# A transformer decoder layer on one core: one tile's gate product moved ahead of another's down product, fewer clock-keeping matmuls before the last transposes, and one small scale computed between six scatter stores

## The chip, the cores and the metric

The kernel runs on one core of a Trainium2 chip. The metric is the device time in microseconds (us) of that core; the time of a kernel is the median of its runs. The engines are PE (matrix products; PEld is its weight load), DVE (vector), ACT (scalar, activation functions), POOL (the general-purpose engine) and SP (which here only issues DMAs). Every engine takes its instructions strictly in the order in which they are written and waits on semaphores.

## The reference

The input x has shape 4 x 256 x 256 in float32, 1024 rows of 256 in all. One decoder layer is computed:

```
x = x + attn(layernorm(x))            # 16 query heads, 4 key/value heads of 16; the sequence has 4 positions
x = x + cross(layernorm(x), ctx)      # softmax(query key^T) of the context mixes the 256 channels of x
x = x + ffn(layernorm(x))             # LN3 below

ffn:  qx, sx, sc = quantise rows to fp8 (row maximum / 448)
      g, u = qx @ fp8(w_gate)^T, qx @ fp8(w_up)^T        # 704 wide
      t = silu(g) * u
      qt = quantise t in the same way (its own row maxima), reordered by down_reorder_index
      y = qt @ fp8(w_down)^T
```

Weights are rounded to fp8 with a scale for each row as well. The two reorderings of the inner dimension are taken into the order in which the rows of the transposed down weights are stored: they are scattered by index to a buffer in DRAM (`down_rows`) and read back in order.

## The kernel before, in words

The 1024 rows are eight tiles of 128 (`NT` = 8), four for each half of the batch (`SEQ` = 4: tiles 0 to 3 are half 0, 4 to 7 half 1). Attention, cross attention and LN3 go half by half. Then the feed-forward part goes tile by tile, as a pipeline over all the engines whose order on each engine is written out by hand. For tile n the steps are:

- PE `gate(n)` (L565, the line that `gate` and `up` share), 4 matmuls of 352 columns into PSUM banks 0 and 1, after `g1_ready` says that `scale_gate(n - 1)` has emptied them;
- DVE `scale_gate(n)` (L1197) multiplies by the weight scales and so frees the banks; ACT `silu(n)` (L888), which uses `z_scale` of the half; POOL `scale_silu(n)` (L426);
- PE `up(n)` (L565), 4 matmuls into banks 2 and 3, after tile n - 1's `activations`;
- DVE `activations(n)` (L1207, writes `t_sb`), `t_maximum` (L1214), `t_scales` (L1219), `t_inverse` (L1224); ACT `t_over_scale` (L787, L784); DVE `sum_t` (L1230) and `difference_t` (L1239), which give the rounded `qt`;
- PE `activations_T(n)` (L604), 6 transposes of `qt`; ACT `t_T(n)` (L784) copies them to `qtT`;
- PE `down(n)` (L619), 6 matmuls of 256 columns; DVE `scale_down(n)` (L1248, writes `o1`), POOL `add_output(n)` (L431), SP stores the tile.

On DVE an iteration of the loop takes, in this order: `activations(n)`, `t_maximum(n)`, `scale_gate(n + 2)` for n from 3 on, `t_scales(n)`, `sum_t(n - 1)`, `t_inverse(n)`, `difference_t(n - 1)`, in iteration 2 `scale_gate(4)`, and `scale_down(n - 2)`. On PE iteration n takes `up(n + 1)`, from n = 3 on `gate(n + 3)`, `activations_T(n - 1)` and `down(n - 1)`. Iteration 2 also has the quantised rows of half 1 transposed (`rounded_T`), and then

```
gate(SEQ)
activations_T(n - 1)      # tile 1
down(n - 1)               # tile 1
gate(SEQ + 1)             # tile 5
```

The last two tiles are split so that the end is short: `qt` of tile 7 is written in two halves, and each is transposed into a bank of its own. Ahead of `activations_T(6)` and again ahead of `activations_T(7)` PE runs `keep_busy(WARM_UP_LAST, 0)`, three float32 matmuls of a block of ones with the identity (L627), whose result nobody reads. Then come `down(6)` and `down(7)`, `scale_down` of both, `last_output` and the store. `WARM_UP_FFN` is not used.

On POOL the order ahead of the feed-forward part is: `inverse_deviation_2(0, 0)` and `(0, 1)` (L353, L355), `file_down_rows()` with six indirect DMAs (L407), one for each block of 128 rows of the transposed down weights, `inverse_deviation_3(0)` with four small operations on 128x4 elements (L361, L364, L366, L368; the last writes `z_scale` of half 0), then a wait for the weight scales, and `scale_silu(0)`. SP waits for all six stores, and then reads the rows back into `qwdT` (L299, L300); `down(0)` is the first to wait for that.

Of the kernel before, what the change touches and what calls it, by code (L numbers as in the profile page):

```python
# [5 lines left out]
def decoder_layer_kernel(nc, x, ctx_feat, w_qkv, w_proj, w_q, b_q, w_k, b_k,  # L6
# [23 lines left out]
    FT = -(-FF // P)  # L30
# [6 lines left out]
    UP_FIRST = P - FLAST  # L37
    FH = FF // 2
    EPS = 1e-5
    WARM_UP_START, WARM_UP_FFN, WARM_UP_LAST = 8, 6, 3  # L40
    FP8_MAX = 448.0
    SCALE = HD ** -0.5

# [13 lines left out]
    with es:  # L57
# [3 lines left out]
        def sem(name):  # L61
            return es.enter_context(nc.semaphore(name))
# [109 lines left out]
        def front_count(n, k=0):  # L172

            return k + 1 if n == 0 else n + 2
# [19 lines left out]
        def like_psum(ap, lo, hi):  # L194
# [13 lines left out]
        wqkv_in, wproj_in, wx_in, ctx_in, idx_in, out_written = (  # L208
            sem(n) for n in ("wqkv_in", "wproj_in", "wx_in", "ctx_in", "idx_in",
                             "out_written"))  # L210
# [102 lines left out]
        def _(gp):  # L313
# [35 lines left out]
            def inverse_deviation_2(h, u):  # L349

                sl = slice(h * SEQ + 2 * u, h * SEQ + 2 * u + 2)
                gp.wait_ge(var_ready[0], h * SEQ + 2 * u + 2)
                gp.tensor_scalar(veps[:, 1, sl], row_var[:, 0, sl], VAR_UNIT, EPS, ALU.mult, ALU.add).then_inc(veps2_ready, 1)  # L353
                gp.wait_ge(veps2_ready, 2 * h + u + 1)
                gp.tensor_tensor(rstd[:, 1, sl], veps[:, 1, sl], neg_half[:, 0:2], ALU.pow).then_inc(rstd2_ready, 1)  # L355

            def inverse_deviation_3(h):

                sl = slice(h * SEQ, (h + 1) * SEQ)
                gp.wait_ge(var_ready[1], (h + 1) * SEQ)  # L360
                gp.tensor_scalar(veps[:, 2, sl], row_var[:, 1, sl], VAR_UNIT * HID ** 2, EPS * HID ** 2,  # L361
                                 ALU.mult, ALU.add).then_inc(veps3_ready, 1)
                gp.wait_ge(z_inv_ready, h + 1)
                gp.tensor_scalar(z_negstep[:, sl], z_step[:, sl], -1.0, 1.0, ALU.mult, ALU.mult).then_inc(rstd3_ready, 1)  # L364
                gp.wait_ge(veps3_ready, h + 1)
                gp.tensor_tensor(rstd[:, 2, sl], veps[:, 2, sl], neg_half[:, :], ALU.pow).then_inc(rstd3_ready, 1)  # L366
                gp.wait_ge(rstd3_ready, 2 * h + 2)
                gp.tensor_tensor(z_scale[:, sl], z_negstep[:, sl], rstd[:, 2, sl], ALU.mult).then_inc(z_scale_ready, 1)  # L368
# [28 lines left out]
                    gp.tensor_scalar(wgu_sb[:, i, :], wgu_sb[:, i, :], w_inv[:, i:i + 1], 1.0,  # L397
                                     ALU.mult, ALU.mult).then_inc(w_val_ready, 1)

            def file_down_rows():  # L400

                gp.wait_ge(idx_in, 32)
                for t in range(FT):
                    if t % 3 == 0:
                        gp.wait_ge(qwT_out, t // 3 + 1)
                    n = P if t < FT - 1 else FLAST
                    gp.indirect_dma_start(  # L407
                        qwdT_dram, bass.IndirectOffsetOnAxis(ap=idx_sb[0:n, t:t + 1], axis=0),
                        qwdT_file[0:n, t, :], None,
                    ).then_inc(qwdT_stored, 16)  # L410
# [3 lines left out]
            over_scale(1)  # L414
            inverse_deviation_2(0, 0)
            inverse_deviation_2(0, 1)
            file_down_rows()
            inverse_deviation_3(0)

            def scale_silu(n):  # L420

                if n >= 3:
                    gp.wait_ge(qt_ready, n - 2)
                for k, (lo, hi) in enumerate(front_passes(n)):
                    gp.wait_ge(silu_done, front_count(n, k))
                    gp.tensor_tensor(sg[:, n % 2, lo:hi], sg[:, n % 2, lo:hi], wsb_gu[:, 1, lo:hi],  # L426
                                     ALU.mult).then_inc(sg_scaled, 1)
# [26 lines left out]
        def _(pe):  # L454
# [95 lines left out]
            def rounded_T(h, part, b):  # L550

                pe.wait_ge(qx_ready, 2 * h + part + 1)
                bb = bank[b][:, :].bitcast(BF16)
                k = 0
                for j in ((0,), (1, 2, 3))[part]:
                    for c in range(KC):
                        last = pe.transpose(bb[:, k * P:(k + 1) * P],
                                            qx[:, h * SEQ + j, c * P:(c + 1) * P], identb[:, :])
                        k += 1
                last.then_inc(qxT_ps, 1)  # L560

            def gate_or_up(n, a, k):

                for c in range(KC):
                    last = pe.matmul(bank[FFN_BANKS[a][k]][:, 0:FH], qxT[:, n, c, :],  # L565
                                     qguT[:, c, a, k * FH:(k + 1) * FH],
                                     start=(c == 0), stop=(c == KC - 1))
                return last

            def gate(n):  # L570
                for k in range(2):
                    if n == 0:
                        pe.wait_ge(qxT_out, 1)
                        pe.wait_ge(qwT_out, 4)
                    else:
                        pe.wait_ge(g1_ready, front_count(n - 1, k))
                        if n == 1:
                            pe.wait_ge(qxT_out, 2)
                        if n == SEQ:
                            pe.wait_ge(qxT_out, 3)  # L580
                        if n == SEQ + 1:
                            pe.wait_ge(qxT_out, 4)
                    gate_or_up(n, 0, k).then_inc(gate_ps, 1)

            def up(n):
                if n == 0:
                    pe.wait_ge(qxT_out, 2)
                    pe.wait_ge(qwT_out, 6)
                for k in range(2):
                    if n >= 1:  # L590
                        pe.wait_ge(t_ready, front_count(n - 1, k))
                    gate_or_up(n, 1, k).then_inc(up_ps, 1)

            def activations_T(n):
                if 1 <= n < NT - 1:
                    pe.wait_ge(qtT_out, n)
                if n == NT - 1:
                    pe.wait_ge(g1_ready, front_count(NT - 1))

                for k, (lo, hi, b) in enumerate(qt_parts(n)):  # L600
                    pe.wait_ge(qt_ready, n + k + 1)
                    bb = bank[b][:, :].bitcast(BF16)
                    for t in range(lo, hi):
                        last = pe.transpose(bb[:, t * P:(t + 1) * P], qt[:, n % 2, t * P:(t + 1) * P], identb[:, :])  # L604
                    last.then_inc(qtT_ps, 1)

            def down(n):
                pe.wait_ge(qtT_out, n + 1)
                if n == 0:
                    pe.wait_ge(qwdT_in, 32)  # L610
                b = LAST_DOWN_BANKS.get(n, DOWN_BANK)
                if n == NT - 2:
                    pe.wait_ge(t_ready, front_count(NT - 1))
                elif 1 <= n < NT - 2:
                    pe.wait_ge(o1_ready, n)
                for t in range(FT):
                    if n == NT - 1 and t == FT // 2:
                        pe.wait_ge(qtT_out, n + 2)
                    last = pe.matmul(bank[b][:, 0:HID], qtT[:, n % 2, t, :], qwdT[:, t, :],  # L619
                                     start=(t == 0), stop=(t == FT - 1))  # L620
                last.then_inc(down_ps, 1)

            def keep_busy(count, b):


                for _ in range(count):
                    pe.matmul(bank[b][:, 0:P], ones[:, :], ident[:, :], start=True, stop=True)  # L627
# [123 lines left out]
            for n in range(1, NT):  # L751
                if 1 < n < NT - 1:
                    up(n + 1)
                if SEQ - 1 <= n and n + 3 < NT:
                    gate(n + 3)
                if n + 2 == SEQ:
                    rounded_T(1, 0, QX_BANKS[1][0])
                    rounded_T(1, 1, QX_BANKS[1][1])
                    gate(SEQ)
                if n == NT - 1:  # L760
                    keep_busy(WARM_UP_LAST, 0)
                activations_T(n - 1)
                if n == NT - 1:
                    keep_busy(WARM_UP_LAST, 0)
                    activations_T(n)
                down(n - 1)
                if n + 2 == SEQ:
                    gate(SEQ + 1)
            down(NT - 1)


# [570 lines left out]
```

## Time and profile before

| what | us |
|---|---|
| median of the runs (lowest, highest) | 116.17 (116.11, 116.31) |
| the profiled execution | 117.06 |
| its span, from the first to the last instruction | 115.2 |
| mean granted TensorE clock in it | 0.867 of full speed |

The profile is that of one execution. Its own time is 117.06 us, 1.86 us more than its span, and 0.89 us more than the median of the runs. The granted clock is a share of 2.4 GHz: a 1.00 in a row of windows is 2.4 GHz and a 0.50 is 1.2 GHz. The times of single instructions and waits in the rows below are from this execution, in us from the start of the span.

### The profile page before, as it was taken

How to read it: one execution, taken by the hardware profiler on the slowest of the kernel's cores; microseconds unless marked ns; L12 is line 12 of the kernel's file. 1: busy time of each engine (PE TensorE's matmuls, PEld its weight loads, DVE VectorE, ACT ScalarE, POOL GpSimd, SP SyncE). 2: the span in 40 equal slices, each digit the busy share in tenths (PEclk: the TensorE clock that was granted, in tenths of full speed). 3: DMA queues.
4: the chain of work that ended last, by engine and by line, in shares of the span. 5: the costliest groups of instructions: out<-in, count | busy, mean ns of one | idle time of the engine just before them, and what ended most of it. 6: DMA issues, size and time to landing. Idle time of an engine off the chain costs nothing.

```text
span 115.2 us, 1679 instructions
## 1 busy us (share of the span) xinstructions
PE 89.8 (78%) x509; PEld 65.8 (57%) x509; DVE 99.2 (86%) x193; ACT 80.7 (70%) x179; POOL 59.6 (52%) x89
## 2 busy tenths in 40 slices
PE   3954999999999998999759992463779466496980
PEld 3834658478986876899538770322343333154960
DVE  0359699999999999999986989999958999999942
ACT  3117977788199879789968898891944785956730
POOL 7056894006912986777878923508143816513040
PEclk9999999999999999999999999655555997555589
DMA  3899980000000007011130000000001010002012
GB/s 74 244 388 336 273 257 0 0 6 0 0 3 3 0 2 275 29 46 46 33 117 10 6 0 0 0 0 0 0 0 46 3 46 25 26 3 91 0 46 91
DMA packets 8403, 7.26 MB, mean 63 GB/s; under 512 B 1565, under 2 KB 7786, under 8 KB 8394
## 3 DMA queue, kind: packets, MB, share of 16 engines
q1 hardware_dynamic: 7466, 6.79, 18.9%
q0 software_dynamic: 192, 0.36, 0.9%
q10 hardware_dynamic: 736, 0.00, 0.4%
q8 instruction: 4, 0.07, 0.2%
q14 instruction: 5, 0.04, 0.1%
HBM read 5.74 MB, written 1.42 MB: 62 GB/s over the span
## 4 chain that ended last, share of the span: by engine, by line
PE 51%; DVE 22%; issue 9%; ACT 9%; DMA 5%; SPq 1%; DVEq 0%; ACTq 0%
PE psum L480 9%; PE psum L517 6%; PE psum L619 5%; DMA wqkv_sb<-n_L_attn_weight_qkv_dram 5%; PE psum L505 5%; PE psum L565 4%; PE psum L493 4%; PE psum L459 3%; PE psum L666 3%; PE psum L686 3%; PE psum L627 2%; DVE x_sb L1186 2%; DVE t_sb L1207 2%; DVE x_sb L1162 2%; ACT qtT L784 2%
## 5 line engine op out<-in xcount | busy, mean ns | idle before, releaser
L426 POOL TENSOR_TENSOR area<-area,wsb_gu 128x704 f32<-128x704 f32 (+1 forms) x9 | 13.6, 1512 | 16.5 <-DVE qt L1239 9.3
L565 PE MATMUL psum<-qguT,qxT 128*128 128x352 bf16 x64 | 15.6, 394 | 0.3 <-ACT qxT L784 0.3
L619 PE MATMUL psum<-qwdT,qtT 128*128 128x256 bf16 x48 | 9.2, 349 | 6.7 <-ACT qtT L784 6.7
L397 POOL TENSOR_SCALAR wgu_sb<-wgu_sb,w_inv 128x256 f32<-128x256 f32 x11 | 7.3, 686 | 8.3 <-ACT w_big L787 8.3
L888 ACT ACTIVATE area<-area,z_scale 128x704 f32<-128x704 f32 (+1 forms) x9 | 7.2, 810 | 5.7 <-DVE area L1197 5.6
L480 PE MATMUL psum<-wqkvT,z1T 128*128 128x384 f32 (+1 forms) x32 | 10.6, 487 | 0.0
L565 PEld LDWEIGHTS psum<-qguT,qxT 128*128 128x128 bf16 x64 | 7.2, 118 | 5.6 <-ACT qxT L784 0.7
L619 PEld LDWEIGHTS psum<-qwdT,qtT 128*128 128x128 bf16 x48 | 4.9, 117 | 9.4 <-ACT qtT L784 8.0
L1197 DVE TENSOR_TENSOR area<-psum,wsb_gu 128x704 f32<-128x704 f32 (+1 forms) x9 | 7.2, 805 | 3.2 <-PE psum L565 3.2
L431 POOL TENSOR_TENSOR x_sb<-o,x_sb 128x256 f32<-128x256 f32 x7 | 5.0, 726 | 8.8 <-DVE o L1248 6.4
L493 PE MATMUL psum<-ident,area 128*128 128x128 f32 x80 | 9.6, 278 | 0.0
L604 PE MATMUL psum<-identb,qt 128*128 128x128 bf16 x48 | 5.5, 270 | 5.3 <-DVE qt L1239 5.3
L493 PEld LDWEIGHTS psum<-ident,area 128*128 128x128 f32 x80 | 9.2, 192 | 0.3 <-DVE area L1082 0.2
L787 ACT ACTIVATE t_big<-t_sb,t_inv 128x704 bf16<-128x704 f32 x8 | 7.0, 881 | 3.1 <-DVE t_inv L1224 2.6
L604 PEld LDWEIGHTS psum<-identb,qt 128*128 128x128 bf16 x48 | 4.1, 122 | 8.3 <-issue 8.2
L627 PE MATMUL psum<-ident,ones 128*128 128x128 f32 x28 | 6.9, 430 | 2.0 <-POOL identb L323 2.0
L480 PEld LDWEIGHTS psum<-wqkvT,z1T 128*128 128x128 f32 x32 | 6.1, 225 | 3.1 <-issue 1.1
L407 POOL DMA_INDIRECT down_rows<-qwdT_file,idx_sb x6 | 6.8, 1140 | 1.7 <-issue 1.7
L784 ACT ACTIVATE qtT<-psum 128x768 bf16<-128x768 bf16 (+1 forms) x9 | 6.5, 729 | 1.8 <-PE psum L604 1.8
L517 PE MATMUL psum<-qkT,z1T 128*128 128x256 f32 x32 | 7.3, 382 | 0.3 <-ACT z1T L784 0.3
L505 PE MATMUL psum<-wprojT,z_sb 128*128 128x256 f32 x32 | 7.5, 381 | 0.0
L627 PEld LDWEIGHTS psum<-ident,ones 128*128 128x128 f32 x28 | 6.3, 332 | 2.0 <-POOL identb L323 2.0
(133 smaller groups left out, 250.0 us busy)
## 6 DMA issues: line engine op xcount, KB each, us to landing
out_dram<-x_sb SPq DMA_DIRECT2D x8, 128.0 KB, 1.7
wd_sb<-in_L_ffn_w_down_dram SPq DMA_DIRECT2D x2, 352.0 KB, 5.9
wsb_gu<-scale_rows SPq DMA_DIRECT2D x2, 352.0 KB, 3.5
wgu_sb<-in_L_ffn_w_gate_dram SPq DMA_DIRECT2D x1, 640.0 KB, 8.0
wgu_sb<-in_L_ffn_w_up_dram SPq DMA_DIRECT2D x1, 640.0 KB, 5.9
x_sb<-in_x_dram SPq DMA_DIRECT2D x2, 256.0 KB, 3.5
x_sb<-in_x_dram SPq DMA_DIRECT2D x1, 512.0 KB, 7.1
ctx_sb<-in_ctx_dram SPq DMA_DIRECT2D x1, 512.0 KB, 8.6
```

What stands on the lines that cost most here:

```text
L397: gp.tensor_scalar(wgu_sb[:, i, :], wgu_sb[:, i, :], w_inv[:, i:i + 1], 1.0, ALU.mult, ALU.mult).then_inc(w_val_ready, 1)
L426: gp.tensor_tensor(sg[:, n % 2, lo:hi], sg[:, n % 2, lo:hi], wsb_gu[:, 1, lo:hi], ALU.mult).then_inc(sg_scaled, 1)
L480: last = pe.matmul(bank[QKV_BANKS[h][s]][:, lo:QKV], z1T[:, c, n * P:(n + 1) * P], wqkvT[:, c, lo:], start=(c == 0), stop=(c == KC - 1))
L493: last = pe.matmul(bank[banks[u]][:, (2 * c + j) * P:(2 * c + j + 1) * P], pv[:, h, first_pair[q] + k, c * P:(c + 1) * P], ident[:, :], st ...
L505: last = pe.matmul(x1_ps(n), attT[:, h, c, (2 * u + j) * P:(2 * u + j + 1) * P], wprojT[:, c, :], start=(c == 0), stop=(c == KC - 1))
L517: last = pe.matmul(bank[XM_BANKS[h][u]][:, j * HID:(j + 1) * HID], x1T[:, c, n * P:(n + 1) * P], xa_T[:, s, c, :], start=(c == 0), stop=(c ...
L565: last = pe.matmul(bank[FFN_BANKS[a][k]][:, 0:FH], qxT[:, n, c, :], qguT[:, c, a, k * FH:(k + 1) * FH], start=(c == 0), stop=(c == KC - 1))
L604: last = pe.transpose(bb[:, t * P:(t + 1) * P], qt[:, n % 2, t * P:(t + 1) * P], identb[:, :])
L619: last = pe.matmul(bank[b][:, 0:HID], qtT[:, n % 2, t, :], qwdT[:, t, :], start=(t == 0), stop=(t == FT - 1))
L627: pe.matmul(bank[b][:, 0:P], ones[:, :], ident[:, :], start=True, stop=True)
L784: return act.activation(dst, src, ACT.Copy, scale=scale)
L888: act.activation(sg[:, n % 2, lo:hi], g1[:, n % 2, lo:hi], ACT.Silu, scale=z_scale[:, n:n + 1]).then_inc(silu_done, 1)
```

## The change

Three places are edited. On PE, `gate` of tile 5 is issued ahead of `down` of tile 1 in iteration 2. At the end, `keep_busy` ahead of `activations_T(7)` issues one matmul and not three (the three ahead of `activations_T(6)` stay). On POOL, `inverse_deviation_3(0)` is issued after the first four of the six indirect DMAs and ahead of the last two.

```
-    WARM_UP_START, WARM_UP_FFN, WARM_UP_LAST = 8, 6, 3
+    WARM_UP_START, WARM_UP_LAST, WARM_UP_END = 8, 3, 1
...
-            def file_down_rows():
-
-                gp.wait_ge(idx_in, 32)
-                for t in range(FT):
+            def file_down_rows(tiles):
+
+                if tiles[0] == 0:
+                    gp.wait_ge(idx_in, 32)
+                for t in tiles:
                     if t % 3 == 0:
                         gp.wait_ge(qwT_out, t // 3 + 1)
...
-            file_down_rows()
+            file_down_rows((0, 1, 2, 3))
             inverse_deviation_3(0)
+            file_down_rows((4, 5))
...
                 if n == NT - 1:
-                    keep_busy(WARM_UP_LAST, 0)
+                    keep_busy(WARM_UP_END, 0)
                     activations_T(n)
-                down(n - 1)
                 if n + 2 == SEQ:
                     gate(SEQ + 1)
+                down(n - 1)
             down(NT - 1)
```

## Rows read from the trace of the kernel before

**Rows 1.** The page: busy time, share of the span, instructions.
```profile
PE 89.8 (78%) x509; PEld 65.8 (57%) x509; DVE 99.2 (86%) x193; ACT 80.7 (70%) x179; POOL 59.6 (52%) x89
```

**Rows 2.** The chain that ended last, 84 to 87 us: start, length, what.
```profile
84.24 1.46 PE psum L619 x6
85.70 1.19 PE psum L565 x4
```

**Rows 3.** Timeline of DVE: start, length, engine, line, operation, idle before it.
```profile
82.13 0.89 DVE L1197 TENSOR_TENSOR area<-psum,wsb_gu 128x704 f32<-128x704 f32 x1 [0.23 <-PE psum L565]
...
84.24 0.89 DVE L1214 TENSOR_REDUCE t_max<-t_sb 128x1 f32<-128x704 f32 x1
86.91 0.89 DVE L1197 TENSOR_TENSOR area<-psum,wsb_gu 128x704 f32<-128x704 f32 x1 [1.78 <-PE psum L565]
...
89.57 0.48 DVE L1248 SCALAR_TENSOR_TENSOR o<-psum,o_scale,wsb_d 128x256 f32<-128x256 f32 x1
...
94.73 0.88 DVE L1207 TENSOR_TENSOR t_sb<-psum,area 128x704 f32<-128x704 f32 x1
...
99.50 0.88 DVE L1207 TENSOR_TENSOR t_sb<-psum,area 128x704 f32<-128x704 f32 x1
```

**Rows 4.** Timeline of PE, 82 to 91 us.
```profile
82.04 0.80 PE L604 MATMUL psum<-identb,qt 128*128 128x128 bf16 x6
...
85.49 3.72 PE L565 MATMUL psum<-qguT,qxT 128*128 128x352 bf16 x12
```

**Rows 5.** Timeline of POOL, 85 to 87 us.
```profile
85.09 1.67 POOL L426 TENSOR_TENSOR area<-area,wsb_gu 128x704 f32<-128x704 f32 x1 [4.06 <-ACT area L888]
```

**Rows 6.** Windows of PE: stretch, length, busy (instructions), granted clock, DMA share, GB/s.
```profile
84.20:89.20 5.00, 4.96 (x18) 0.50 0.08 26
89.80:93.30 3.50, 2.39 (x20) 0.99 0.10 34
93.30:96.70 3.40, 1.15 (x12) 1.00 0.02 6
...
105.30:110.20 4.90, 4.87 (x27) 0.50 0.09 31
110.20:112.00 1.80, 1.80 (x18) 0.95 0.09 30
```

**Rows 7.** The chain that ended last, 108 to 112 us.
```profile
108.08 0.70 PE psum L604 x6
108.78 1.39 PE psum L627 x6
110.16 0.49 PE psum L604 x6
110.65 1.37 PE psum L619 x12
```

**Rows 8.** Timeline of DVE, two halves of qt of tile 7.
```profile
108.74 0.96 DVE L1239 SCALAR_TENSOR_TENSOR qt<-t_big,area 128x384 bf16<-128x384 bf16 x2
```

**Rows 9.** Timeline of POOL, 53 to 61 us.
```profile
53.86 1.58 POOL L407 DMA_INDIRECT down_rows<-qwdT_file,idx_sb  x1 [0.30 <-issue]
...
56.97 0.54 POOL L361 TENSOR_SCALAR veps<-row_var 128x4 f32<-128x4 f32 x1
...
58.47 1.04 POOL L366 TENSOR_TENSOR rstd<-veps,neg_half 128x4 f32<-128x4 f32 x1
...
60.80 0.94 POOL L426 TENSOR_TENSOR area<-area,wsb_gu 128x352 f32<-128x352 f32 x1 [1.00 <-ACT area L888]
```

**Rows 10.** Timelines of DVE, ACT, SP and PE around the same work.
```profile
54.53 1.26 DVE L1178 TENSOR_SCALAR x_sb<-z_sb,z_inv 128x256 f32<-128x256 f32 x4
...
58.14 0.37 SPq L299 DMA_DIRECT2D qwdT<-down_rows  x1
...
60.06 1.07 ACT L888 ACTIVATE area<-area,z_scale 128x352 f32<-128x352 f32 x2 [0.21 <-DVE area L1197]
...
74.11 1.46 PE L619 MATMUL psum<-qwdT,qtT 128*128 128x256 bf16 x6 [1.10 <-ACT qtT L784]
```

## The prediction

> **What bounds the kernel now.** I read the page first, then the chain that ended last, then the timelines of the engines around each edit, then the granted clock. DVE is busy for 86% of the span [rows 1]; in the feed-forward part it runs without a gap, and one tile takes 4.77 us, the distance of two `activations`, 94.73 and 99.50 [rows 3]. What matters is therefore where DVE does *not* run. There is one such gap of size beside the first edit: after `t_maximum(3)`, started at 84.24, DVE idles for 1.78 us until `scale_gate(5)` at 86.91, released by PE [rows 3]. The chain of waits names the work it waited for: the six matmuls of `down(1)`, 84.24 to 85.70, and then the four of `gate(5)`, about 1.19 us [rows 2]. `down(1)` sits in front, and its own consumer, `scale_down(1)`, comes only at 89.57 [rows 3]. The other place is the end: `activations_T(7)` starts at 110.16, and the chain of waits shows that it was held by the keep-busy matmuls, 108.78 to 110.16, not by its data [rows 7].
>
> Everything here hangs also on the TensorE clock. It was at half (0.50, 1.2 GHz) from 84.2 to 89.2, while PE was busy for 4.96 of 5.00 us, and full (0.99, 2.4 GHz) right behind that. It stayed full to 96.7, through a stretch with only 1.15 of 3.40 us busy, and was at half afterwards: 0.50 from 105.3 to 110.2, with PE busy for 4.87 of 4.90, and 0.95 in the stretch that follows [rows 6].
>
> **Edit 1, gate(5) ahead of down(1).** Nothing is added; four matmuls and six change places. `gate(5)` needs `g1_ready` of `scale_gate(4)`, which ends at 82.13 + 0.89 = 83.02 [rows 3], and PE has finished `activations_T(1)` by 82.84 [rows 4]. So it starts near 83.07, in time in which PE now idles until 84.24, and at the half clock it lasts some 1.4 us (85.70 + 1.19 less its start at 85.49, which overlaps `down(1)`) [rows 2, 4]: it is done at about 84.45. DVE then takes `scale_gate(5)` as soon as `t_maximum(3)` lets it. That operation ends at 84.24 + 0.89 = 85.13 [rows 3], and the whole idle of 1.78 us goes.
>
> Who is late next? `down(1)` starts at 84.45 rather than 84.24 and ends near 85.8; `scale_down(1)` wants it at 89.57 - 1.78 = 87.79. `up(4)` follows until 87.0, and `activations(4)`, which comes 0.40 after `scale_down(1)`, wants it at 88.2. POOL's `scale_silu(4)` ends at 85.09 + 1.67 = 86.76 [rows 5], also ahead of that. `gate(6)` ends near 88.1, and `scale_gate(6)` is due at about 89.9. No queue but PE's is touched. So the whole DVE sequence moves by 1.78.
>
> What is left is PE at the half clock. Were it at half all through tiles 4 and 5, a tile would cost PE `down` 1.46, `up` 1.19, `gate` 1.19 and six transposes 0.80 [rows 2, 4], some 4.64, and then about 0.9 us of waiting for ACT's copy of `qtT`: 5.5 against DVE's 4.77. From the 1 to 2 us of slack above, that makes `up(6)` 0.3 to 0.4 us late. I expect less, since `gate(5)` makes the busy stretch begin at 83.07 rather than 84.24, so the full clock, which came just behind such a stretch, should come at least as early. I take +0.1, with bounds of 0 and +0.4. Sum of edit 1: -1.68, bounds -1.78 and -1.38.
>
> **Edit 2, one clock-keeping matmul for three.** The three took 1.39 us, 0.46 each [rows 7], so two fewer are 0.9 less on PE; but the data set the floor. The first half of `qt` of tile 7 is written from 108.74, the second ends at 109.70 [rows 8]; PE answers such an event about 0.15 later. Transposes then run 109.4 to 109.75, wait, and 109.85 to about 110.15 (six took 0.49 at the full clock and 0.70 or 0.80 at half) [rows 4, 7]. `down(6)` starts there instead of at 110.65: -0.5. ACT's second copy ends about 0.45 behind the transposes, under the nine matmuls that come first.
>
> The price is the clock. The last twelve matmuls took 1.37 us at the full clock [rows 7]. `down` at half took 1.46 for six [rows 2], so twelve are 2.92: +1.55 if the clock is still at half, and any amount between if it rises on the way. Behind the change the unbroken run of PE at half clock is, ahead of `down(6)`: `down(5)` 1.46, three keep-busy matmuls 1.3, `activations_T(6)` 0.70, one keep-busy 0.46, `activations_T(7)` about 0.75 with one short hole, 4.7 us in all. Now it is 110.65 - 105.33, or 5.3, and the clock was full again within it; the stretch at 84.2 was followed by it after 5.0 [rows 6]. It is close, and I take 0 as the value (both stretches of nearly 5 us ended with the full clock), with +1.55 as the other bound.
>
> The Trainium skill ("TensorE: Matmul & The Clock Gate", Part 4: PE-mode transpose) says that transposes do not count as PE being busy for the clock gate. No row here separates the two kinds. By that rule, 1.5 us of the 4.7 would not help, and the sum of edit 2 would be +1.05 instead of -0.5.
>
> **Edit 3, the LN3 scale between the stores.** Four small operations on POOL move from behind the sixth indirect DMA, 56.97, to behind the fourth, 53.6, and the last two DMAs move back by their length, 59.80 - 56.97 = 2.83 (59.80 is 60.80 less the idle 1.00) [rows 9]. What gets earlier: `z_scale`. ACT's `silu(0)` started at 60.06, released by DVE's `scale_gate(0)`, not by POOL [rows 10], so 0. What gets later: the last store, and with it SP's read of the rows, from 58.14 to about 61; `down(0)` starts at 74.11 and waited for ACT, not for the rows [rows 10], so some 10 us of cover. SP has only output stores behind that read. POOL's own total is unchanged, so `scale_silu(0)` still finds POOL free, with 1.00 us to spare [rows 9]. That leaves a collision: the small operations now meet DVE's `z_values(0)`, four in 1.26 us [rows 10], on the path that sets the end there. Before, an indirect DMA of 1.58 us lay beside them [rows 9]. I take 0; the bounds are -0.1 and +0.9, a wait of DVE for the longest small operation, 1.04 [rows 9].
>
> **Sum.** -1.68 - 0.5 + 0 = -2.18. Against the profiled execution, 117.06, that gives 114.9; against the median, 116.17, which is what is predicted, 114.0.
>
> **The rivals.**
> - *The end goes cold.* The clock is at half when `down(6)` starts: -1.68 - 0.5 + 1.55 = -0.63, or 115.5; partly cold, anything between. For it: the run ahead is 0.6 us shorter, and the margin is unseen. Against it: the two stretches of [rows 6]. 17%. The rule of the Trainium skill named above, on its page "TensorE: Matmul & The Clock Gate", would make it this one.
> - *PE becomes the bound in tiles 4 to 6.* The late `up(6)` grows from 0.1 to 0.4, and edit 3's collision takes a part: 114.2 to 115.0. 9%.
> - *The gain of edit 1 is not there in the timed runs.* The stall of 1.78 is made of matmuls at the half clock. If the timed executions, 0.89 us shorter than the profiled one, have PE at the full clock at 84, `down(1)` and `gate(5)` take about half, 1.3 in place of 2.65, and the stall is 0.5. Alone that gives 115.1; with the end cold, -0.5 - 0.5 + 1.55 = +0.55, or 116.7, slower than before. It decides from the point at which the gain of edit 1 is under 1.05. Against it: PE idles between 82.84 and 84.24. 5% for slower.
> - *The edits do nothing*, because `scale_gate(5)` is released by something just as late. All its other inputs are named above and are early: 3%.
> - *More than forecast*, the clock full earlier and for longer: 113.1 to 113.4. 6%.
>
> The forecast has the remaining 60%, with a range of its own of 113.5 to 114.5. To hold 8 in 10 the range reaches into the partly cold end and PE's late tiles: 113.3 to 115.2. A change within 0.2% (0.23 us) cannot be told from none. Faster 0.91, same 0.03, slower 0.06.
>
> **What would show it.** Right: DVE's idle before `scale_gate(5)` gone (under 0.1), and `gate(5)` near 83.1, `down(1)` behind it; `activations(4)` near 88.2; transposes of tile 7 beginning within 0.2 us of their data; the last twelve matmuls in about 1.4 us at a granted clock near 1; `silu(0)` unmoved. Wrong: those twelve taking over 2 us, idle of DVE ahead of `activations(6)` or `(7)` on PE, `z_values(0)` over 1.3 us, or POOL late for `scale_silu(0)`.

## The result

| | median of runs (lowest, highest), us | runs |
|---|---|---|
| before | 116.31 (115.62, 117.13) | 19 |
| changed | 115.45 (115.06, 116.47) | 19 |

The ratio is 0.9935 with a 95% interval of 0.9915 to 0.9954, so the changed kernel is 0.86 us faster by the medians, and 0.5 to 1.0 us by the interval. The median of before is 0.14 above the 116.17 from which the forecast was reckoned. The prediction was 114.0, in a range of 113.3 to 115.2: the sign was right, but the gain forecast is 2.5 times what was measured, and the time lies above the range. The profiled execution of the changed kernel took 115.28 us with a span of 113.4. That is 1.8 us less than the profiled one of before, which took 117.06 and so lies at the upper edge of its 19 runs. A difference of two profiled executions is not the difference of the kernels; below, the traces are read for single waits, and the size of each edit is taken from runs.

The stall that the change was predicted to remove is gone. These are DVE's rows of the changed kernel (timeline: start, length, engine, line, operation; lines are two higher than before); they answer to [rows 3].

```profile
83.97 0.89 DVE L1216 TENSOR_REDUCE t_max<-t_sb 128x1 f32<-128x704 f32 x1
84.77 0.88 DVE L1199 TENSOR_TENSOR area<-psum,wsb_gu 128x704 f32<-128x704 f32 x1
85.57 0.95 DVE L1221 TENSOR_SCALAR t_scale<-fp_div,t_max 128x2 f32<-128x2 f32 x1
86.44 0.88 DVE L1232 SCALAR_TENSOR_TENSOR area<-t_big,area 128x704 f32<-128x704 bf16 x1
87.24 0.15 DVE L1226 RECIPROCAL t_inv<-t_scale 128x2 f32<-128x2 f32 x1
87.35 1.29 DVE L1241 SCALAR_TENSOR_TENSOR qt<-t_big,area 128x704 bf16<-128x704 bf16 x1
88.57 0.47 DVE L1250 SCALAR_TENSOR_TENSOR o<-psum,o_scale,wsb_d 128x256 f32<-128x256 f32 x1
88.96 0.88 DVE L1209 TENSOR_TENSOR t_sb<-psum,area 128x704 f32<-128x704 f32 x1
```

`scale_gate(5)` follows `t_maximum(3)` after 0.80 us, where it took 2.67 before [rows 3]: -1.87. But two operations behind it have become longer. `t_scales(3)`, on 128x2 elements, took 0.95 us, and `difference_t(2)` took 1.29. Neither shows as idle time of DVE, so no list of waits names them; one sees them only by comparing the length of like operations. The kernel before had these rows in the same place:

```profile
87.72 0.22 DVE L1219 TENSOR_SCALAR t_scale<-fp_div,t_max 128x2 f32<-128x2 f32 x1
87.84 0.89 DVE L1230 SCALAR_TENSOR_TENSOR area<-t_big,area 128x704 f32<-128x704 bf16 x1
...
88.76 0.89 DVE L1239 SCALAR_TENSOR_TENSOR qt<-t_big,area 128x704 bf16<-128x704 bf16 x1
...
89.97 0.88 DVE L1207 TENSOR_TENSOR t_sb<-psum,area 128x704 f32<-128x704 f32 x1
```

From `t_scales(3)` to `activations(4)` is 2.25 us there and 3.39 in the changed kernel: +1.14. So the trace itself leaves 1.87 - 1.14 = 0.73 us of edit 1. What lay beside them is in the timeline of POOL, first of the changed kernel:

```profile
84.82 1.68 POOL L428 TENSOR_TENSOR area<-area,wsb_gu 128x704 f32<-128x704 f32 x1 [4.07 <-ACT area L890]
86.45 1.44 POOL L433 TENSOR_TENSOR x_sb<-o,x_sb 128x256 f32<-128x256 f32 x1
```

`scale_silu(4)` ends at 86.50 and `t_scales(3)` at 86.52. `add_output(0)` began with `sum_t(2)`, at 86.45, took 1.44 in place of 0.72 and ended at 87.89; `difference_t(2)`, started at 87.35, is longer by 0.40. Before, POOL's `scale_silu(4)` ran at the same time (85.09 to 86.76, [rows 5]), but it lay under DVE's *idle* time.

PE's timeline of the changed kernel, which answers to [rows 4], shows the exchange: `gate(5)` and `down(1)` behind it.

```profile
82.80 1.13 PE L567 MATMUL psum<-qguT,qxT 128*128 128x352 bf16 x4 [0.24 <-DVE area L1199]
83.96 0.83 PE L621 MATMUL psum<-qwdT,qtT 128*128 128x256 bf16 x6
```

The windows of PE that answer to [rows 6] are these (stretch, length, busy, granted clock). In this execution the clock rose near 83.6, and in that of before near 89.9; it was at half again later, and full for the last matmuls. The place of the rise is not set by the order of the matmuls alone: in two profiled executions of one kernel, e10 and e15 below, it lies near 89.3 and near 83.1.

```profile
80.40:83.70 3.30, 3.06 (x17) 0.52 0.00 0
83.90:90.50 6.60, 2.98 (x23) 0.99 0.07 21
90.60:93.90 3.30, 3.30 (x16) 0.51 0.12 40
104.10:107.60 3.50, 3.42 (x20) 0.52 0.18 61
108.80:110.20 1.40, 1.36 (x13) 1.00 0.00 0
```

The chain at the end answers to [rows 7]: the transposes of tile 7 start at 108.19, 0.70 after the first half of `qt` was begun at 107.49, and were 1.42 behind it before (110.16 less 108.74, [rows 7, 8]).

```profile
108.19 0.65 PE psum L606 x6
108.85 1.32 PE psum L621 x12
```

### The profile page after: what moved, and what is told of

It reads as the page before. It is cut to its first block, busy times and chain, and to the rows that moved or that the text cites. A ratio compares the mean times of both kernels' runs of the same rounds, so it can differ in the third digit from the quotient of the medians.

```text
span 113.4 us, 1671 instructions
## 1 busy us (share of the span) xinstructions
PE 86.4 (76%) x505; PEld 63.5 (56%) x505; DVE 100.0 (88%) x193; ACT 80.8 (71%) x179; POOL 60.2 (53%) x89
## 3 DMA queue, kind: packets, MB, share of 16 engines
HBM read 5.74 MB, written 1.42 MB: 63 GB/s over the span
## 4 chain that ended last, share of the span: by engine, by line
PE 47%; DVE 29%; issue 8%; ACT 7%; DMA 4%; POOL 1%; SPq 0%; DVEq 0%; ACTq 0%; POOLq 0%
PE psum L482 9%; PE psum L519 6%; PE psum L567 5%; PE psum L507 5%; PE psum L495 4%; DMA x_sb<-in_x_dram 4%; PE psum L461 3%; PE psum L668 3%; PE psum L621 3%; PE psum L688 3%; DVE t_sb L1209 3%; DVE qt L1241 3%; DVE area L1232 2%; DVE x_sb L1188 2%; DVE x_sb L1164 2%
## 5 line engine op out<-in xcount | busy, mean ns | idle before, releaser
L567 PE MATMUL psum<-qguT,qxT 128*128 128x352 bf16 x64 | 15.1, 377 | 0.9 <-DVE area L1199 0.6
L621 PE MATMUL psum<-qwdT,qtT 128*128 128x256 bf16 x48 | 8.2, 323 | 5.2 <-ACT qtT L786 5.2
L433 POOL TENSOR_TENSOR x_sb<-o,x_sb 128x256 f32<-128x256 f32 x7 | 5.7, 826 | 8.0 <-DVE o L1250 5.6
L1241 DVE SCALAR_TENSOR_TENSOR qt<-t_big,area 128x704 bf16<-128x704 bf16 (+2 forms) x9 | 7.6, 855 | 0.1
L1216 DVE TENSOR_REDUCE t_max<-t_sb 128x1 f32<-128x704 f32 x8 | 7.1, 885 | 0.2
L1209 DVE TENSOR_TENSOR t_sb<-psum,area 128x704 f32<-128x704 f32 (+1 forms) x9 | 7.2, 802 | 0.1
```

The source lines that it names most:

```text
L1209: v.tensor_tensor(like_psum(t_sb[:, n % 2, :], lo, hi), ffn_psum(1, lo, hi), like_psum(sg[:, n % 2, :], lo, hi), ALU.mult).then_inc(t_read ...
L1241: v.scalar_tensor_tensor(qt[:, b, lo:hi], t_big[:, b, lo:hi], M_LEAST, t_val[:, b, lo:hi], ALU.max, ALU.subtract).then_inc(qt_ready, 1)
```

## The experiments

Each kernel was timed beside the kernel before on the same chip. The theory after the result: DVE's operations are held by POOL operations that lie below them, and that takes back most of edit 1 (theory 1); edit 2 is worth less than the 0.5 us of the prediction, since the shorter stream of matmuls lets the end run at the half clock in a part of the executions (theory 2). The rivals are given with each run.

### The three edits one by one (e1, e2, e3)

```
e1:  -                down(n - 1)                         e2:  -  keep_busy(WARM_UP_LAST, 0)
                      if n + 2 == SEQ:                         +  keep_busy(1, 0)
                          gate(SEQ + 1)                           activations_T(n)
     +                down(n - 1)                         e3:  the order of POOL alone
```

> The kernel before with gate(5) ahead of down(1) and nothing else. My theory now: the stall of 1.78 us goes, but DVE's t_scales(3) and difference_t(2) then lie under POOL's scale_silu(4) and add_output(0) and are held by them, as in the trace of the changed kernel (0.95 in place of 0.22, 1.29 in place of 0.89), so that 1.1 comes back: -0.7 us, or about 115.6 where the kernel before has 116.3. The theory of the prediction: no such loss, -1.7, or 114.6. Third, that edit 1 gives nothing in timed runs: 116.3.

> The kernel before with one clock-keeping matmul in place of three ahead of the transposes of tile 7, and nothing else. If the clock at the end is as in the profile of the kernel before, -0.5 us. If the shorter busy run leaves the last twelve matmuls at the half clock in a part of the executions, the mean gain is smaller, 0 to -0.3, and single runs spread more, up to +1 for those at half. If always cold: +1.0.

> The kernel before with the LN3 scale of half 0 between the fourth and the fifth indirect DMA, and nothing else. Prediction: no change within 0.2 us, z_values(0) of DVE within 0.1 us of the 1.26 it took before. Rival, the collision with the four small operations of POOL: z_values(0) or the operation behind it longer by 0.3 to 0.9, and the time up by as much. Second rival, a gain of 0.2 to 0.3, since the changed kernel's trace has everything at 82 us 0.28 earlier.

| | median, us | before beside it | ratio (95%) |
|---|---|---|---|
| e1, edit 1 alone | 115.53 | 116.22 | 0.993 (0.9905 to 0.9955) |
| e2, edit 2 alone | 116.28 | 116.22 | 1.0018 (0.9985 to 1.005) |
| e3, edit 3 alone | 116.46 | 116.22 | 1.0007 (0.9978 to 1.0037) |

Edit 1 gives the whole gain, 0.7 to 0.8 us (0.5 to 1.1 by the interval), as theory 1 has it, and e1's trace shows 0.95 and 1.29 again. Edit 3 gives and costs nothing that can be seen (-0.3 to +0.4 us), and `z_values(0)` took 1.13 us in its trace. Edit 2 gives no gain that the runs can see (at most 0.2 us), although its profiled execution shows the saving that was predicted: the chain that ended last of e2 has the last transposes 0.14 us behind their data, and `down(6)` begins at 109.47, 1.35 us after 108.12, the start of the halves of `qt`; before it was 110.65 - 108.74 = 1.91 [rows 7, 8].

```profile
108.12 0.57 DVE qt L1239
...
108.82 0.65 PE psum L604 x6
109.47 1.32 PE psum L619 x12
```

### Taking the POOL operation away from below (e4)

```
+            add_output(0)
             for n in range(SEQ, NT):
                 scale_silu(n)
-                if n < NT - 1:
+                if SEQ < n < NT - 1:
                     add_output(n - SEQ)
```

> The changed kernel (all three edits) with POOL's add_output(0) ahead of scale_silu(4), where POOL is idle, in place of behind it. Theory that DVE is held by POOL's operation below it: difference_t(2) is back to 0.9 us (1.29 in the changed kernel), t_scales(3) stays near 0.95, and the time falls by 0.4 us below the changed kernel, to about 115.05. Rival, that the long operations come from something else (a late instruction, a semaphore, the clock): no change, 115.45.

DVE's timeline of e4:

```profile
85.69 0.95 DVE L1222 TENSOR_SCALAR t_scale<-fp_div,t_max 128x2 f32<-128x2 f32 x1
86.55 0.88 DVE L1233 SCALAR_TENSOR_TENSOR area<-t_big,area 128x704 f32<-128x704 bf16 x1
...
87.47 0.89 DVE L1242 SCALAR_TENSOR_TENSOR qt<-t_big,area 128x704 bf16<-128x704 bf16 x1
```

`difference_t(2)` is back to 0.89 and `t_scales(3)` still 0.95, as expected. The median is 115.26 beside 116.22, ratio 0.9913 (0.9882 to 0.9943). The step from the changed kernel is 0.2 to 0.3 us, where 0.4 was expected; the intervals of the two overlap, so it is the rows, not the time, that decide here. From `t_scales(3)` to `activations(4)` e4's trace has 2.98, 0.41 less than the 3.39 of the changed kernel.

### Shortening the overlap with scale_silu(4) (e5, again as e11)

On ACT, on top of e4:

```
+                if n == 2:
+                    silu(SEQ)
                 if n >= 1:
                     t_T(n - 1)
-                if n in (0, 2):
-                    silu(n + 2)
+                if n == 0:
+                    silu(2)
```

> The kernel of e4 with, on ACT, silu(4) ahead of the copy t_T(1). POOL's scale_silu(4) can then start about 0.7 us earlier, near 84.1, and ends about 0.15 to 0.3 after t_scales(3) has begun, in place of 0.9. Theory that DVE is held for as long as POOL's operation below it lasts: t_scales(3) takes 0.3 to 0.5 us in place of 0.95, and the time falls by 0.5 below e4, to about 114.7. Rival, that t_scales(3) is long for a reason of its own: it stays at 0.95, time as e4.

> The kernel of e5 again, as the partner of e10 and e12 on one chip. The hold of DVE gone but for 0.05 us: 1.1 us below the changed kernel in the trace; in timed runs 0.6 to 1.1 below it, 114.4 to 114.9, with some runs about 1 us above the rest if the end is at half clock in them.

The timeline of DVE of e5, and then that of POOL:

```profile
86.33 0.25 DVE L1224 TENSOR_SCALAR t_scale<-fp_div,t_max 128x2 f32<-128x2 f32 x1
86.50 0.88 DVE L1235 SCALAR_TENSOR_TENSOR area<-t_big,area 128x704 f32<-128x704 bf16 x1
...
88.62 0.88 DVE L1212 TENSOR_TENSOR t_sb<-psum,area 128x704 f32<-128x704 f32 x1
```

```profile
84.89 1.67 POOL L428 TENSOR_TENSOR area<-area,wsb_gu 128x704 f32<-128x704 f32 x1 [0.18 <-ACT area L891]
```

POOL's operation now ends at 86.56, 0.23 after `t_scales(3)` began, and `t_scales(3)` takes 0.25. The distance to `activations(4)` is 2.29, where the changed kernel has 3.39. e11, the same kernel, has 0.25 and 2.29 as well. The median of e5 is 114.78 beside 116.51, ratio 0.9814 (0.9765 to 0.9863), but its six runs lie between 113.55 and 115.84, and the profiled one is the longest of them; that of e11 is 114.99 beside 116.42, ratio 0.9882 (0.9843 to 0.992), 0.1 above the range expected. The rows show theory 1 from this side. Its worth in time is seen best in e15 against e14 below, one chip and the same three clock-keeping matmuls: they differ by `add_output(0)` and `silu(4)` moved ahead, and have 114.55 and 115.25, 0.7 us.

### Making the collision in the kernel before (e6)

```
+            add_output(0)
+            gp.wait_ge(gate_ps, 2 * (SEQ + 2))       # gate(5) done
             for n in range(SEQ, NT):
                 scale_silu(n)
```

> The kernel before, none of the three edits, with POOL's add_output(0) ahead of scale_silu(4) and scale_silu(4) held until gate(5) is done, so that it lies from about 86.9 to 88.6 over t_scales(3), which starts at 87.7 there. Its result is not needed before 89.9. Theory of the hold: t_scales(3) takes about 1.0 us in place of 0.22, and the kernel is 0.7 to 0.8 us slower than before, 117.0. Rival, that the long t_scales comes with the moved gate: 0.22, no change, 116.2.

None of the three edits is in e6. Its timeline of DVE, and then that of POOL:

```profile
86.80 0.89 DVE L1199 TENSOR_TENSOR area<-psum,wsb_gu 128x704 f32<-128x704 f32 x1 [1.78 <-PE psum L567]
87.61 0.93 DVE L1221 TENSOR_SCALAR t_scale<-fp_div,t_max 128x2 f32<-128x2 f32 x1
```

```profile
86.85 1.67 POOL L426 TENSOR_TENSOR area<-area,wsb_gu 128x704 f32<-128x704 f32 x1 [2.74 <-PE psum L567]
```

The long `t_scales(3)` appears without the moved gate. From `scale_gate(5)` to `activations(4)` the trace has 90.57 - 86.80 = 3.77 where the kernel before has 89.97 - 86.91 = 3.06: +0.71. The runs give less: 116.88 beside 116.51, ratio 1.0028 (1.0008 to 1.0049), so +0.1 to +0.6 us, where 0.7 to 0.8 was expected. That the hold needs none of the three edits is shown; why the time grows by only about half of it is open.

### Who is held is decided by who starts first (e7)

e4 with `gp.wait_ge(t_scale_ready, SEQ)` ahead of `scale_silu(4)`.

> The kernel of e4 with POOL's scale_silu(4) held until t_scales(3) is done, so that it starts near 86.0 in place of 84.8. If only the order of issue decides who is held, t_scales(3) takes 0.22 us, sum_t(2), which reads two SBUF operands, starts ahead of POOL or beside it, and one of the two is longer: POOL's operation 2.4 in place of 1.68 (activations(4) then waits up to 0.4), or sum_t(2) 1.6 in place of 0.89. Time: between 0.3 below e4 and equal to it. Rival, that only the small tensor_scalar is ever held and the large operations share freely: 0.7 below e4, 114.5.

The timeline of e7, where four rows of DVE and POOL stand in order of time:

```profile
85.53 0.22 DVE L1224 TENSOR_SCALAR t_scale<-fp_div,t_max 128x2 f32<-128x2 f32 x1
...
85.66 0.88 DVE L1235 SCALAR_TENSOR_TENSOR area<-t_big,area 128x704 f32<-128x704 bf16 x1
...
85.83 2.24 POOL L428 TENSOR_TENSOR area<-area,wsb_gu 128x704 f32<-128x704 f32 x1 [1.92 <-DVE t_scale L1224]
...
86.58 2.25 DVE L1244 SCALAR_TENSOR_TENSOR qt<-t_big,area 128x704 bf16<-128x704 bf16 x1
```

`t_scales(3)` is short, `sum_t(2)` started first and is not held, POOL's operation is longer by 0.56, and then `difference_t(2)` takes 2.25: it starts at 86.58 and gets its 0.9 us only from about POOL's end, 88.07. Both my expectation and the rival missed the size: the loss has moved to a larger operation, and the kernel is slower than e4: 115.95 beside 116.42, ratio 0.9963 (0.9936 to 0.9991), where e4 has 0.9913 on another chip, so about 0.6 us.

The Trainium skill ("SBUF — State Buffer", Who interferes with whom) says that DVE and GpSimd share one pair of SBUF ports as an exclusive lock: a DVE instruction with two SBUF inputs, or in a two-port mode that `tensor_scalar` can enter, fully blocks or is blocked by a GpSimd (here POOL) instruction that reads SBUF, and whichever issued first goes first. The traces agree: 0.95 for 0.22 behind POOL, 2.24 for 1.68 behind DVE. They also agree with its other half, that a DVE instruction with at most one SBUF input, outside those modes, is not held: `t_maximum(4)`, with one input, kept 0.89 beside POOL's `scale_silu(5)`, and `scale_gate(5)`, one of whose two inputs is in PSUM, kept 0.88.

### The clock at the end (e8, e9, e10, e12, and the profiles of e5 and e11)

e8 is e4 with no clock-keeping matmul ahead of `activations_T(7)`; e9 is e4 with two added ahead of `down(5)`; e10 is e11 with three ahead of `activations_T(7)`; e12 is e11 with three added ahead of `down(5)`:

```
                 activations_T(n - 1)
+                if n == NT - 2:
+                    keep_busy(2, 0)          # e9; 3 in e12
                 if n == NT - 1:
                     keep_busy(WARM_UP_END, 0)          # 1; 0 in e8; 3 in e10
```

> The kernel of e4 with no clock-keeping matmul ahead of the transposes of tile 7, where e4 has one and the kernel before three. The data of tile 7 set the start of the transposes in e4 too (8.13 after keep-busy ended at 8.00), so nothing is to be won. If the shorter run of PE work leaves the clock at half for the last twelve matmuls in more executions, which is my theory of why edit 2 alone gave nothing, it is 0.1 to 0.5 us slower than e4 and spreads more. Rival, that edit 2 gave nothing because in timed runs the three matmuls run at the full clock and cost nothing: same as e4 within 0.1.

> The kernel of e4 with two clock-keeping matmuls added between the transposes of tile 5 and down(5), where PE waits about 1 us for ACT's copy. The run of unbroken PE work ahead of the end is then longer by about 1.7 us and costs no path anything. Theory of the cold end: the last twelve matmuls are at the full clock in nearly all executions, mean 0.2 to 0.4 us below e4, and less spread. Rival (the end was not cold): same as e4, or up to 0.1 slower where the added matmuls delay down(5).

> The kernel of e5 with three clock-keeping matmuls ahead of the transposes of tile 7, as the kernel before has, in place of one. If edit 2 is worth what I predicted, it is 0.5 us slower than e11. If what one matmul saves is lost again in executions whose last twelve matmuls run at the half clock (2.56 us in the profile of e5), it is equal to e11 within 0.2 and has fewer runs above 115.5.

> The kernel of e11 with three clock-keeping matmuls added ahead of down(5), where PE waits about 1.1 us for ACT's copy (0.64 us at the full clock, 1.28 at half, then 0.3 late). Theory that the cold end costs e11 in a part of the executions: mean 0.1 to 0.4 below e11 and less spread. Rival, no cold end worth the name: equal or up to 0.2 slower.

| | median (lowest, highest), us | ratio (95%) |
|---|---|---|
| e8, on e4, none | 115.03 (114.33, 115.55) | 0.9871 (0.9828 to 0.9915) |
| e9, on e4, one, two earlier | 114.97 (114.72, 115.34) | 0.9872 (0.9838 to 0.9906) |
| e11, one | 114.99 (114.69, 115.33) | 0.9882 (0.9843 to 0.992) |
| e10, on e11, three | 114.25 (114.04, 114.78) | 0.9827 (0.9788 to 0.9865) |
| e12, on e11, one, three earlier | 114.56 (114.34, 114.98) | 0.985 (0.9812 to 0.9888) |

The half clock at the end is to be seen in e11's profiled execution. PE's timeline first, then the windows (stretch, length, busy, granted clock):

```profile
105.82 0.50 PE L607 MATMUL psum<-identb,qt 128*128 128x128 bf16 x6 [1.19 <-DVE qt L1244]
106.16 0.44 PE L630 MATMUL psum<-ident,ones 128*128 128x128 f32 x2
107.29 0.65 PE L607 MATMUL psum<-identb,qt 128*128 128x128 bf16 x6 [0.69 <-DVE qt L1244]
107.78 2.41 PE L622 MATMUL psum<-qwdT,qtT 128*128 128x256 bf16 x12
```

```profile
101.50:104.60 3.10, 1.96 (x18) 1.00 0.25 85
104.60:107.70 3.10, 1.22 (x14) 1.00 0.00 0
107.80:108.20 0.40, 0.40 (x7) 0.92 0.00 0
108.20:110.20 2.00, 1.99 (x10) 0.50 0.19 66
```

In this execution the clock was full *before* the end. All PE work was then short, PE was busy for only 1.22 of 3.10 us, and the clock fell to half near 108.1, inside the last twelve matmuls, which took 2.41 us (2.56 in e5's profile), where the timeline of the changed kernel has 1.47. In the kernel before, the changed one and e2 the clock was at half, PE was busy almost without a break, and it rose ahead of the last twelve. In e10's, with three matmuls, it was again so, and the profile has these windows and this chain:

```profile
102.90:106.05 3.15, 3.13 (x17) 0.50 0.14 47
106.10:107.50 1.40, 1.40 (x15) 0.91 0.00 0
```

```profile
106.37 0.77 PE psum L630 x6
107.14 0.54 PE psum L607 x6
107.69 1.32 PE psum L622 x12
```

The three matmuls took 0.77 here and not the 1.39 of [rows 7], because the clock rose while they ran. So their cost to the path is not fixed either. What it was in each profiled execution shows in the time from the start of the first half of `qt` of tile 7 to the start of the last `scale_down`, both from DVE's timeline (before: 112.05 - 108.74; e14: 110.63 - 107.92):

| matmuls ahead of `activations_T(7)` | us, by kernel |
|---|---|
| three | before 3.31; e3 2.95; e6 2.82; e15 2.76; e1, e10 and e14 2.71 |
| five | e16 2.71 |
| one | changed and e2 2.70; e4, e7, e9, e12 and e13 2.71; e11 3.64; e5 3.79 |
| none | e8 2.71 |

Of the seven with three matmuls, the one of before, from which the prediction was made, is that in which they cost most, 0.6 us over e2. In e1, e10 and e14 they cost nothing. In e14 the clock was full while they ran, and they had ended 0.25 before the data came:

```profile
107.50 0.89 PE L629 MATMUL psum<-ident,ones 128*128 128x128 f32 x6
108.63 0.66 PE L606 MATMUL psum<-identb,qt 128*128 128x128 bf16 x6 [0.25 <-DVE qt L1241]
```

This is the rival that was named with e8: where the three run at the full clock, taking two away saves nothing. It can account for e2's missing gain, at least in part, without any cold end; e3 and e6, the other two with PE's order of before, lost only 0.25 and 0.12 over e2. The cold end is seen in two of the eighteen profiled executions, both of one kernel (e5 and e11); that it costs the changed kernel or e2 anything, as theory 2 has it, is not shown. What makes the clock fall is open as well. In e8, with no matmul there, PE was busy for still less of the 3.10 us ahead of `down(6)`, and yet the clock stayed full to the end (a window of PE, as above):

```profile
105.30:108.40 3.10, 1.08 (x14) 1.00 0.00 0
```

It had risen near 103.4 in e8, and near 97.9 in e11.

On one chip, three of them beat one by 0.74 us (e10, e11), where e10's expectation had 0.5 slower or equal, and one with three added earlier beats one alone by 0.43 (e12, e11). e11's six runs lie between 114.69 and 115.33, none near the 114.15 that its profiled run would have without the 0.94 of the cold end; so whether all of them ended cold, or lost time in another way, is not known. On the kernel of e4 no such effect is seen: e8, with none, and e9, with one and two earlier, were timed on one chip and are equal, 115.03 and 114.97. I had expected e8 to be slower than e4, and it was not (115.03 against 115.26, on another chip). How often an execution ends at the half clock is not settled.

### Edit 2 on the changed kernel itself (e13, e14) and more of them (e15, e16)

e14 is the changed kernel with three matmuls again; e13 the changed kernel once more. e15 is e10 once more, e16 has five in place of three.

> The changed kernel itself, as the partner of e14 on one chip: 0.7 to 0.9 us below the kernel before.

> The changed kernel with three clock-keeping matmuls ahead of the transposes of tile 7 again, so edits 1 and 3 alone. The prediction gave edit 2 a gain of 0.5 us: then this is 0.5 slower than e13. e10 and e11 had the three matmuls 0.7 us faster: then this is 0.3 to 0.7 faster than e13. If edit 2 is worth nothing either way, as e2 says of the kernel before: equal within 0.2.

> The kernel of e10 again (edits 1 and 3, POOL's output of tile 0 first, silu(4) first on ACT, three clock-keeping matmuls), the best so far, as the partner of e16: 114.25, some 2.0 below the kernel before.

> The kernel of e15 with five clock-keeping matmuls in place of three. At the full clock they take 1.07 us and still fit ahead of the data of tile 7; at half they take 2.1 and delay its transposes by about 0.9 us more than three do. If the cold end is what costs, and three do not prevent it everywhere: equal or 0.2 faster. If three are enough: 0.2 to 0.5 slower.

| | median (lowest, highest), us | ratio (95%) |
|---|---|---|
| e13, changed | 115.67 (115.09, 116.39) | 0.9945 (0.9922 to 0.9968) |
| e14, changed but edit 2 | 115.25 (114.88, 115.91) | 0.9916 (0.989 to 0.9942) |
| e15 | 114.55 (114.33, 114.74) | 0.9855 (0.9818 to 0.9893) |
| e16 | 114.43 (114.39, 115.01) | 0.9858 (0.9822 to 0.9894) |

Without edit 2 the changed kernel is 0.42 us faster by the medians. The intervals overlap, and the two profiled executions end alike (2.71 in both), so on this kernel alone edit 2 lies between nothing and a loss; with e10 against e11 it is a loss, and with e2 no gain that the runs can see. Five matmuls are as good as three, as far as five and four runs can tell. The best order found is that of e10 and e15: edits 1 and 3, `add_output(0)` and `silu(4)` moved ahead, three matmuls; by the medians 2.2 and 1.8 us below the kernel before.

## Why the prediction was wrong

- **The stall and its end** were right: 1.78 us of idle time gone, `gate(5)` at 82.80 in the free time of PE, `down(1)`, `up(4)` and `gate(6)` early enough.
- **"So the whole DVE sequence moves by 1.78"** is the step that failed. I asked of every other engine whether its result comes in time, and POOL's `scale_silu(4)` did, at 86.50. I did not ask over which DVE operations it lies once these come earlier. Operations of full length on a moved engine were taken at their length before; two of them became 0.73 and 0.40 longer. Measured: edit 1 is -0.7 to -0.8 (e1), not -1.68. Of the signs that the prediction named for being right, this is the one that failed: `activations(4)` came at 88.96 and not near 88.2. The price stood as a term of edit 3, "a collision", bounded there by 0.9, and I had not applied it to edit 1, where it happened.
- **The hold was there to be read** in the trace of the kernel before. POOL's L368, on 128x4 elements, took 0.20 at 59.59, with no DVE operation beside it that has two SBUF inputs, and 0.91 at 80.13, beside `sum_t(1)`:

```profile
59.59 0.20 POOL L368 TENSOR_TENSOR z_scale<-z_negstep,rstd 128x4 f32<-128x4 f32 x1
...
80.09 0.88 DVE L1230 SCALAR_TENSOR_TENSOR area<-t_big,area 128x704 f32<-128x704 bf16 x1
80.13 0.91 POOL L368 TENSOR_TENSOR z_scale<-z_negstep,rstd 128x4 f32<-128x4 f32 x1
```

- **PE at the half clock in tiles 4 to 6**, +0.1: 0 in the traces. In no kernel with edit 1 does DVE wait for PE between `scale_gate(5)` and `activations(7)`, not even in e10, where the clock was at half until 89.3. In the changed kernel it rose ahead of `down(1)`, which took 0.83 where it had taken 1.46.
- **Edit 2**, -0.5, failed in its size: e2 has 1.0018, no gain that can be seen, and e10 against e11 a loss. The saving is real where the execution looks like the profiled one of before (e2: 1.35 for 1.91). But "the three took 1.39" was read from one execution, in which the clock was at half while they ran; in three of the other six with three matmuls they took nothing from the path. I looked for the danger in a clock that rises too late; e5's and e11's profiles show one that was full and falls. The rival "the end goes cold" had a price of the right kind (up to +1.55 predicted, 2.41 - 1.47 = +0.94 and 2.56 - 1.47 = +1.09 seen), but no run shows that it happened in the changed kernel, whose last twelve matmuls took 1.47.
- **Edit 3**, 0, was right: e3 is 1.0007. `z_values(0)` took 1.14 us, `silu(0)` was again released by DVE, with 0.20 us of idle before it, and SP read the rows at 60.6, 13 us ahead of `down(0)` at 73.8. The moved operations cost DVE nothing. POOL's own changed their lengths, L361 from 0.54 [rows 9] to 1.04 and L364 from 0.92 to 0.21, and the four together hardly (2.70 before, 2.78 in the changed kernel).
- **The rule on transposes** could not be tested: no run separates them from matmuls in what they do to the clock.

The forecast was -2.2 and the runs have -0.86, a miss of 1.3. The two wrong terms make it up within what the runs can tell: 0.9 from edit 1 and 0.5 from edit 2.

## What to carry to other kernels

When a stall is removed from DVE, lay the moved sequence over POOL's operations as well as behind them: an operation with two SBUF inputs, or a small `tensor_scalar`, waited here for a POOL operation that had started first, and this showed as a longer operation and never as idle time. POOL's work is better put under DVE's reductions and under its operations that read PSUM, which kept their length in these traces. A saving at a place that depends on the TensorE clock has to be judged over many executions, since a profile shows only one course of the clock. Filler matmuls that end before the data come cost nothing, and three in place of one were worth 0.7 us in one kernel (e10), 0.4 that is not clear of the noise in another (e14), and nothing in a third (e2).

## What was not expected

- A 128x2 operation of 0.22 us took 0.93 to 0.95 us three times over, and ended each time within 0.1 us of the end of POOL's operation (changed, e4, e6), and a 0.89 us one took 2.25 (e7).
- The hold is mutual: POOL's 1.68 became 2.24 (e7), and 0.72 became 1.44 (changed).
- The last twelve matmuls took 1.47 or 2.41 us in kernels that differ by two filler matmuls (e10, e11), with the clock in the slower one full until they began.
- Three filler matmuls cost the path 0.6 us in one execution and nothing in three others.
- The same kernel before gave single executions from 115.62 to 117.13, 1.3%, nearly twice the 0.86 us that was to be measured.
